# A four-layer convolution and attention kernel: depthwise taps shared between TensorE and VectorE, and token shifts made by products

## The edit

Taps 3 to 8 are computed by VectorE into one tile, which enters the accumulation on TensorE by one product with the centring matrix. ScalarE writes the gaps and the ones of the split tile at the start, and loads its function tables at other places. The arithmetic for the filters' weights and the folding of the batch norms stands later in VectorE's program, and the remainders of images 4 to 7 in chunks 1 to 4 of the loop. In layer 1 the sum of trunk and branch is partly formed in TensorE's accumulation (the second module's first product and cv3 take trunk and hid in turn), and the last activation's factor of 1/6 is applied by ScalarE. The shifted copies come from products of the tokens with a shifted identity, one group of 32 output partitions for each shift, and the evictions are 128 partitions by 512 columns.

```diff
+        PE_TAPS = 3
+
+        def tap_input(p):
+            i, j = divmod(p, 3)
+            return xn_pad[:, :, i:i + H, j:j + W]
+
+        DW_ROWS = 2 * HP - 2
+        dw_part = ln_all[:, 2:4].rearrange("p a n -> p (a n)")[:, 0:DW_ROWS * W].rearrange("p (y x) -> p y x", x=W)
+        dw_part_2 = ln_all[:, 2:4].rearrange("p a n -> p (a n)")[:, 0:2 * HP * W].rearrange("p (b n) -> p b n", b=B2)[:, :, 0:T]
+
+        def tap_rows(p):
+            i, j = divmod(p, 3)
+            return xn_pad[:].rearrange("p b y x -> p (b y) x")[:, i:i + DW_ROWS, j:j + W]
...
-        tok_4 = sb("tok_4", [P, NB * BQ, 4, C])
+        EDGE = 16
+        shifter = sb("shifter", [P, EDGE + P])
...
-        def shifted_half(j, h):
-            t0, t1 = h * P, min((h + 1) * P, T - 4 * j)
-            ch = slice(j * C, (j + 1) * C)
-            src = PS[ch, 2 * h:2 * h + 2, :].rearrange("p k (b t) -> p (k b) t", t=P)
-            return *(u[ch, :, PAD + 4 * j + t0:PAD + 4 * j + t1] for u in (u_hi, u_lo)), src[:, :, 0:t1 - t0]
+        def shifted(i):
+            h, half = divmod(i, 2)
+            cols, bs = slice(PAD + h * P, PAD + (h + 1) * P), slice(half * BQ, (half + 1) * BQ)
+            return u_hi[:, bs, cols], u_lo[:, bs, cols], PS[:, i, :].rearrange("p (b t) -> p b t", t=P)
...
-        TAPS_AT = {b * NCH + k: (j,) for j, (b, k) in enumerate((b, k) for b in range(1, 5) for k in range(TURN_AT))}
+        TAPS_AT = {b * NCH + k: (j,) for j, (b, k) in
+                   enumerate((b, k) for b in range(1, 6) for k in range(TURN_AT) if 1 <= NCH * (b - 1) + k <= 20 and (b, k) != (5, 1))}
+        IMAGE_AT = {1: 4, 2: 5, 3: 6, 4: 7}
...
-        MIX_AT = (4, 7, 8, 9)
+        MIX_AT = (7, 8, 9, 10)
...
-            pool.wait_ge(xn_ready, B2)
-            points = parts[:].rearrange("t q n p r -> t (q n p) r")
-            gaps = points[:, :, 0:3 * STRIP].rearrange("t a (i r) -> t a i r", i=3)[:, :, :, 3 * G:STRIP]
-            nc.gpsimd.memset(gaps, 0.0).then_inc(gaps_zero, 1)
-            nc.gpsimd.memset(points[:, :, 3 * STRIP:LANES], 0.0).then_inc(gaps_zero, 1)
-            pool.wait_ge(gaps_zero, 2)
-            nc.gpsimd.memset(parts[:, :, :, :, ONE_ROW:ONE_ROW + 1], 1.0).then_inc(ones_set, 1)
...
-            for b in range(B):
+            def image_rest(b):
                 pool.wait_ge(img_hi_ready, b + 1)
                 nc.gpsimd.tensor_tensor(img_lo[:, b], img[:, b], img_hi[:, b].bitcast(F32), ALU.subtract).then_inc(img_lo_ready, 1)
+
+            image_rest(0)
+            pool.wait_ge(first_parts, 1)
+            for b in range(1, 4):
+                image_rest(b)
...
+                if q in IMAGE_AT:
+                    image_rest(IMAGE_AT[q])
...
+            nc.gpsimd.memset(shifter[:, 0:EDGE], 0.0).then_inc(shifter_ready, 1)
+            nc.gpsimd.tensor_copy(shifter[:, EDGE:EDGE + P], e_("ident")).then_inc(shifter_ready, 1)
+            pool.wait_ge(conv_ready, 2)
+            nc.gpsimd.memset(q_sel[:], 0.0).then_inc(q_zero, 1)
             nc.gpsimd.memset(val2[:, :, C:C + 1], 1.0).then_inc(ones2_set, 1)
-            nc.gpsimd.memset(q_sel[:], 0.0).then_inc(q_zero, 1)
+            pool.wait_ge(conv_ready, 5)
             for u in (u_hi, u_lo):
-                nc.gpsimd.memset(u[:].bitcast(F32), 0.0).then_inc(shift_zero, 1)
+                nc.gpsimd.memset(u[:, :, 0:PAD].bitcast(F32), 0.0).then_inc(shift_zero, 1)
...
-            V.tensor_tensor(dw_taps, e_("centre").unsqueeze(1).broadcast_to([P, NP, P]),
-                            e_("dw_w").unsqueeze(2).broadcast_to([P, NP, P]), ALU.mult).then_inc(dw_taps_ready, 1)
+            V.tensor_tensor(dw_taps[:, 0:PE_TAPS], e_("centre").unsqueeze(1).broadcast_to([P, PE_TAPS, P]),
+                            e_("dw_w")[:, 0:PE_TAPS].unsqueeze(2).broadcast_to([P, PE_TAPS, P]), ALU.mult).then_inc(dw_taps_ready, 1)
...
+            step(V.tensor_scalar(dw_part, tap_rows(PE_TAPS), e_("dw_w")[:, PE_TAPS:PE_TAPS + 1], None, ALU.mult))
+            for p in range(PE_TAPS + 1, NP):
+                last = V.scalar_tensor_tensor(dw_part, tap_rows(p), e_("dw_w")[:, p:p + 1], dw_part, ALU.mult, ALU.add)
+                if p < NP - 1:
+                    step(last)
+            last.then_inc(dw_part_ready, 1)
...
+            fold_norms()
+            tent_y(0)
+            chosen_weight()
+            tent_y(1)
...
+                if q == 2:
+                    scaled_filters()
...
-                step(hard_swish6(2 + 2 * m, hid[:, 0:T]))
-                V.tensor_tensor(trunk[:], trunk[:], hid[:, 0:T], ALU.add).then_inc(conv_ready, 1)
+                hard_swish6(2 + 2 * m, hid[:, 0:T]).then_inc(conv_ready, 1)
+                if m == 0:
+                    dve.wait_ge(conv_ready, 3)
+                    dve.wait_ge(trunk_read, 1)
+                    V.tensor_tensor(trunk[:], trunk[:], hid[:, 0:T], ALU.add).then_inc(conv_ready, 1)
             batch_norm(5)
             V.scalar_tensor_tensor(cat[:], lin[:], 0.1, lin[:], ALU.mult, ALU.max).then_inc(conv_ready, 1)
-            step(hard_swish6(6, hid[:]))
-            V.tensor_scalar(tA[:], hid[:], 1.0 / 6.0, None, ALU.mult).then_inc(conv_ready, 1)
+            dve.wait_ge(conv_ps, 7)
+            V.tensor_scalar(lin[:], PS[:, 1, :], bn_s[:, 6:7], bn_b[:, 6:7], ALU.mult, ALU.add).then_inc(last_lin, 1)
+            dve.wait_ge(last_lin, 1)
+            V.tensor_scalar(relu3[:], lin[:], 3.0, 0.0, ALU.add, ALU.max).then_inc(last_lin, 1)
+            dve.wait_ge(last_lin, 2)
+            dve.wait_ge(sixth_ready, 1)
+            V.scalar_tensor_tensor(tA[:], relu3[:], 6.0, hid[:], ALU.min, ALU.mult).then_inc(conv_ready, 1)
...
-                            many = [P, BQ, 4, C]
-                            V.tensor_tensor(tok_4[:, n], by_token(tok_c[:])[:, n].unsqueeze(2).broadcast_to(many),
-                                            tok_r[:, n].unsqueeze(2).unsqueeze(3).broadcast_to(many),
-                                            ALU.mult).then_inc(tok_normed, 1)
+                            V.tensor_tensor(by_token(tok_n[:])[:, n], by_token(tok_c[:])[:, n],
+                                            tok_r[:, n].unsqueeze(2).broadcast_to([P, BQ, C]), ALU.mult).then_inc(tok_normed, 1)
...
-            dve.wait_ge(shift_ps, 1)
-            hi, _, src = shifted_half(3, 0)
-            V.tensor_copy(hi, src).then_inc(u_hi_v, 1)
-            for h in range(TH):
-                for j in range(4):
-                    hi, lo, src = shifted_half(j, h)
-                    if (h, j) == (0, 3):
-                        dve.wait_ge(u_hi_v, 1)
-                    else:
-                        dve.wait_ge(u_hi_a, 3 * h + j + 1)
-                    V.tensor_tensor(lo, src, hi.bitcast(F32), ALU.subtract).then_inc(u_lo_ready, 1)
+            for i in range(2 * TH):
+                hi, lo, src = shifted(i)
+                dve.wait_ge(u_hi_ready, i + 1)
+                V.tensor_tensor(lo, src, hi.bitcast(F32), ALU.subtract).then_inc(u_lo_ready, 1)
...
+            A.activation(unread[:, 0:1], idle[:, 0:1], ACT.Sqrt)
+            points = parts[:].rearrange("t q n p r -> t (q n p) r")
+            na = BQ * NB * NP
+            gaps = points[:, :, 0:3 * STRIP].rearrange("t a (i r) -> t a i r", i=3)[:, :, :, 3 * G:STRIP]
+            A.activation(gaps, idle[:, 0:1].unsqueeze(1).unsqueeze(3).broadcast_to([P, na, 3, STRIP - 3 * G]),
+                         ACT.Copy, scale=0.0).then_inc(gaps_zero, 1)
+            A.activation(points[:, :, 3 * STRIP:LANES], idle[:, 0:1].unsqueeze(1).broadcast_to([P, na, LANES - 3 * STRIP]),
+                         ACT.Copy, scale=0.0).then_inc(gaps_zero, 1)
+            act.wait_ge(gaps_zero, 2)
+            A.activation(points[:, :, ONE_ROW], idle[:, 0:1].broadcast_to([P, na]), ACT.Copy).then_inc(ones_set, 1)
...
+            A.activation(unread[:, 1:2], idle[:, 1:2], ACT.Gelu)
...
+            act.wait_ge(last_lin, 1)
+            A.activation(hid[:], lin[:], ACT.Copy, scale=1.0 / 6.0).then_inc(sixth_ready, 1)
...
-                act.wait_ge(shift_ps, h + 1)
-                for j in range(4 if h else 3):
-                    hi, _, src = shifted_half(j, h)
-                    A.activation(hi, src, ACT.Copy).then_inc(u_hi_a, 1)
+            for i in range(2 * TH):
+                hi, _, src = shifted(i)
+                act.wait_ge(shift_ps, i + 1)
+                A.activation(hi, src, ACT.Copy).then_inc(u_hi_ready, 1)
...
-            for p in range(NP):
-                i, j = divmod(p, 3)
-                last = M.matmul(PS[:, 3, :], dw_taps[:, p], xn_pad[:, :, i:i + H, j:j + W], start=(p == 0), stop=(p == NP - 1))
-            last.then_inc(centre_ps, 1)
+            for p in range(PE_TAPS):
+                M.matmul(PS[:, 3, :], dw_taps[:, p], tap_input(p), start=(p == 0), stop=False)
+            keep_clock(1)
+            pe.wait_ge(dw_part_ready, 1)
+            M.matmul(PS[:, 3, :], e_("centre"), dw_part_2, start=False, stop=True).then_inc(centre_ps, 1)
...
-            keep_clock(20, TR)
```

(136 more changed lines are left out.)

8 lines of the change are left out of this document (3 added, 5 removed).

## The computation

```python
# layer 0, deformable convolution of the group-normalised input
x1 = conv_depthwise_3x3(xn, dw_w) + dw_b         # nine taps, one weight per channel and tap
x1 = gelu(layernorm(x1) * ln_g + ln_b)
offset, mask = x1 @ w_off + b_off, softmax(x1 @ w_msk + b_msk)
x = x + (bilinear samples of (xn @ w_in + b_in) at offset, weighted by mask) @ w_out + b_out
# layer 1, convolutions; hswish(v) = v * clip(v + 3, 0, 6) / 6
y = hswish(bn(conv1x1(x)))
for m in range(2):
    y = y + hswish(bn(conv3x3(hswish(bn(conv1x1(y))))))
x = hswish(bn(conv1x1(leaky(bn(concat(conv1x1(y), conv1x1(x)))))))
# layer 2, on tokens t (256 per image): causal linear attention, then spectral filters
t = t + linear_attention(ln(t))
t = t + causal_long_convolution(ln(t), filters chosen by softmax(log_weights + gumbel))
# layer 3: softmax attention, then a top-2 mixture of 8 experts
```

## Where the time went without the edit

| quantity | value |
|---|---|
| median time | 363.76 us |
| time of the profiled execution | 363.75 us |
| span of the profiled execution | 361.6 us |
| mean granted TensorE clock | 0.981 |
| TensorE busy | 329.0 us (91%) |
| VectorE busy | 248.0 us (69%) |
| ScalarE busy | 169.9 us (47%) |
| GpSimd busy | 142.3 us (39%) |
| idle products on TensorE (L1134) | 394 instructions, 51.4 us |
| chain that ended last | TensorE 58%, VectorE 23%, ScalarE 9%, issue 6% |

### One profiled run, no edit

The page is one execution under the profiler, slowest core; times in us unless marked ns, Lnnn a source line. Parts: engine busy times, 40 slices in busy tenths (PEclk is TensorE's granted clock), DMA queues, the critical chain, the costliest instruction groups (busy, mean ns, idle before and its releaser), DMA issues.

```text
span 361.6 us, 6278 instructions
## 1 busy us (share of the span) xinstructions
PE 329.0 (91%) x2286; PEld 222.7 (62%) x2286; DVE 248.0 (69%) x488; ACT 169.9 (47%) x334; POOL 142.3 (39%) x176
## 2 busy tenths in 40 slices
PE   8998598999999899998998887979998999999886
PEld 7477344434444444434444347757997999889876
DVE  4579388879788798878866654363859923465586
ACT  2354746657577575656758520005027303394410
POOL 3507566977558384664969744000000000000000
PEclk9999679999999999999999998999999999999999
DMA  5530200000100004910000013000000000000000
GB/s 176 197 48 2 93 23 1 32 29 3 51 2 32 29 25 83 142 23 0 4 1 2 0 35 132 2 0 1 2 0 2 0 2 2 1 2 0 2 1 29
DMA packets 23711, 10.92 MB, mean 30 GB/s; under 512 B 20929, under 2 KB 21953, under 8 KB 23425
## 3 DMA queue, kind: packets, MB, share of 16 engines
q1 hardware_dynamic: 23681, 10.53, 12.5%
HBM read 8.03 MB, written 2.49 MB: 29 GB/s over the span
## 4 chain that ended last, share of the span: by engine, by line
PE 58%; DVE 23%; ACT 9%; issue 6%; POOL 2%; DMA 1%; DVEq 0%; SPq 0%; ACTq 0%
PE PS L1223 12%; PE PS L1235 8%; PE PS L1430 5%; PE PS L1207 5%; DVE prod L671 4%; PE PS L1134 3%; PE PS L1308 3%; DVE u_lo L851 3%; ACT rows L988 2%; PE PS L1156 2%; PE PS L1300 2%; DVE mhat L664 2%; PE PS L1251 2%; PE PS L1492 2%; PE PS L1529 1%
## 5 line engine op out<-in xcount | busy, mean ns | idle before, releaser
L671 DVE SCALAR_TENSOR_TENSOR prod<-tent_x,PS 128x512 f32<-128x512 f32 (+1 forms) x160 | 92.8, 626 | 2.8 <-PE PS L1223 1.0
L1001 ACT ACTIVATE tent_x<-PS 128x512 f32<-128x512 f32 (+1 forms) x80 | 44.4, 555 | 46.5 <-PE PS L1209 46.0
L486 POOL TENSOR_SCALAR tent_x<-tent_x 128x512 f32<-128x512 f32 (+1 forms) x80 | 45.8, 580 | 40.2 <-ACT tent_x L1001 38.4
L1223 PE MATMUL PS<-mhat_hi,img_hi 64*128 64x512 f32 (+1 forms) x160 | 53.5, 504 | 4.9 <-DVE prod L671 3.8
L1134 PE MATMUL PS<-idle 128*128 128x128 f32 x394 | 51.4, 286 | 1.0 <-POOL idle L457 1.0
L1134 PEld LDWEIGHTS PS<-idle 128*128 128x128 f32 x394 | 49.2, 201 | 3.8 <-issue 2.6
L490 POOL TENSOR_TENSOR mhat_lo<-mhat,mhat_hi 128x512 fp32r<-128x512 f32 (+1 forms) x40 | 47.9, 1197 | 5.2 <-ACT mhat_hi L1008 2.6
L664 DVE SCALAR_TENSOR_TENSOR mhat<-PS,above 128x512 f32<-128x512 f32 (+1 forms) x40 | 25.4, 636 | 27.3 <-PE PS L1209 26.2
L1223 PE MATMUL PS<-mhat_hi,img_lo 64*128 64x512 f32 (+1 forms) x160 | 41.1, 397 | 0.0
L1235 PE MATMUL PS<-prod,deform 128*32 128x512 f32 (+1 forms) x320 | 39.2, 562 | 0.1
L1223 PE MATMUL PS<-mhat_lo,img_hi 64*128 64x512 f32 (+1 forms) x160 | 38.1, 379 | 0.0
(11 more groups left out here) (287 smaller groups left out, 546.6 us busy)
## 6 DMA issues: line engine op xcount, KB each, us to landing
taps<-taps_dram SPq DMA_DIRECT2D x16, 120.0 KB, 4.2
cblock<-cblock_dram SPq DMA_DIRECT2D x1, 1585.5 KB, 6.4
mix<-mix_dram SPq DMA_DIRECT2D x1, 1462.0 KB, 6.2
taps_dram<-taps_half SPq DMA_DIRECT2D x4, 256.0 KB, 2.1
taps_dram<-taps_half SPq DMA_DIRECT2D x4, 224.0 KB, 2.3
deform<-deform_dram SPq DMA_DIRECT2D x1, 788.5 KB, 6.8
img<-m_plus_dram SPq DMA_DIRECT2D x1, 512.0 KB
img<-m_minus_dram SPq DMA_DIRECT2D x1, 512.0 KB
```

The lines of the kernel that those rows point to most:

```text
L486: nc.gpsimd.tensor_scalar(tent, tent, -1.0, 1.0, ALU.mult, ALU.add).then_inc(tent_ready, 1)
L671: V.scalar_tensor_tensor(prod[:, q % 2, 2 * k + half, 0:w], tent_x[:, q % NBUF, half, 0:w], 0.0, PS[:, SUM + 2 * k + half, 0:w], ALU.max, ...
L1001: A.activation(tent_x[:, q % NBUF, half, 0:w], PS[:, REP_X, 0:w], ACT.Abs).then_inc(dist_x_ready, 1)
L1223: last = M.matmul(PS[:, SUM + 2 * k + half, 0:w], image[g, b, k, :], points[g, q % NBUF, 0:w], start=(i == 0), stop=(i == 2))
```

## On the chip

The edit saved 1.6% of the run time.

The kernel after took 357.55 us (median of 4 runs, 356.68 to 358.37), the kernel before beside it 363.52 us (4 runs): ratio 0.9837, 95% interval 0.9808 to 0.9866, 6.0 us faster. Measured again beside the experiments it took 357.05 us (4 runs, 356.72 to 360.13) against 363.68 us (13 runs), ratio 0.9823 (0.9773 to 0.9873). Ratios leave out executions more than 1.5% above the fastest of their kernel; there are two, of 366.04 and 367.08 us, both in the run with the memsets put back.

The account below looks back on a forecast made before the run. The change was taken to act where TensorE waits: prelude, convolution chain and token shifts. From 363.8 us: prelude -5.2, loop +1.3, convolutions -1.2, shifts +2.6, giving 361.3 us, range 356 to 366.

Parts of the forecast that it names:

- the convolutions: Convolution chain: two trunk additions of 0.43 us leave the path and the final scaling is partly hidden, 1.2 us gained.
- The shifts: Token shifts before the spectral products: 5 us freed, 176 fp32 instructions at about 0.045 us cost 7.9, net 2.6 us lost.
- The prelude: Start to first eviction of rows: taps end 3.5 us earlier, but image rounding caps the gain at 5.2 us, not 6.5.
- The loop: Loop after the prelude: filter arithmetic (8 steps in chunk 2) and four image remainders come back there, 1.3 us lost.

## Looking back

### Why the prediction came out as it did

The prediction gave 361.3 us (range 356 to 366); 357.55 was measured. It had the direction; its gain of 2.5 us was less than half of the 6.0. Two steps failed: it put the gain from moving GpSimd's memsets at nothing, where they were worth 2.85 us, and it sized the products that make the shifted copies at nearly twice their cost, a loss of 2.6 us where 1.03 was gained. Together that is 6.5 us. That the time still lies in the range is luck: smaller gains and losses that it had not counted, 2.05 us of them at the end of the kernel, took back 3.6 us of it in the profiled execution; without them the sum would have been 354.8 us.

**The main cause of the measured gain**, the largest that a run shows by itself, is where GpSimd's memsets stand. In the kernel before, those of q_sel, u_hi and u_lo ran when layer 1 began, and VectorE's relu beside one took 2.15 us instead of 0.29; TensorE, idle for 1.86 us meanwhile, then worked at a granted clock of 0.50 (1.2 GHz) for part of the first 3x3 convolution. Moved alone, in the kernel before, they take the convolutions of layer 1 from 28.60 to 25.75 us, and the whole from 363.68 to 362.33; put back alone, in the kernel after, they cost 3.7 us there, and the whole change is worth 0.3% (362.97 us) instead of 1.8%. The prediction counted 1.2 us for the convolutions (two trunk additions of 0.43 off the path, the scaling partly hidden). That held: 1.07 us. But it passed over the 2.85 us of the memsets, though the row of a 2.15 us relu among others of 0.29 was in the trace. The Trainium skill, "GPSIMD Engine Reference", section "Specifications", states that GpSimd shares its SBUF interfaces with VectorE, with contention for VectorE instructions in a 2-port perf mode or with two SBUF inputs. The traces agree in that the two engines contend: the relu reads SBUF alone and was held until the memset ended, while the operation before it, from PSUM, took its 0.55 us. An operation with two SBUF inputs was not held by a memset: the one right behind the relu took 0.43 us beside the memset of u_lo, as it does elsewhere.

**The shifts: the term that was mis-sized.** The copies shifted by 4, 8 and 12 tokens come from 176 instructions of TensorE. The prediction saw rightly that narrow evictions of u_lo hardly count, because TensorE is busy nearly throughout, and that these instructions stand on the path. It took 0.045 us for each, 7.9 us, and so a loss of 2.6 (7.9 less the 5 that it saw free is 2.9; it gives no reason for the rest). They took 4.2 us, 0.024 each, and the stretch is 1.03 us shorter; with the old shifts put back alone it is 13.72 us again instead of 12.69. The guess came from products with 128-column weights, 0.11 us each. What it missed is that four instructions for four groups of 32 output partitions run side by side: such a set with 128 columns of data takes 0.11 us, as long as one idle product of 128 columns, and the short ones, of 4 to 12 columns, take 0.010 us each. This term was 3.6 us off.

**The prelude.** The forecast was that the taps end 3.5 us earlier (3.05 in the profiled execution) and that the images, whose stores SyncE starts at 13.3 us whatever ScalarE does, then cap the gain at 5.2 us, at 29.8. The eviction came at 30.37, 4.59 us gained; idle products of TensorE that ended at 29.88 had been left out of account. The cap is real: with all nine taps back on TensorE the projection was ready at 9.75 instead of 12.24 and the stores still started at 13.32; and in three more traces with six taps on VectorE the rows were transposed by 28.94 at the latest, yet ScalarE, with the images to round first, read them at 30.12 to 30.22. With nine taps on TensorE the taps were read 3.0 us later than in these three and the eviction came 1.7 to 1.8 us later. What the prelude gained beside the taps (table loads, the split free of GpSimd) no run tests by itself.

**The loop.** 1.3 us were to come back, for the filter arithmetic and the image remainders; it was 1.8. Without the arithmetic this changed by 0.2 us at most, so the cause given is not shown. The remainder operations of GpSimd beside VectorE (a product of 144 columns took 0.72 instead of 0.31 us) are argued, not tested.

**The attention stretch** took 0.37 us more than before (28.06 against 27.69); nothing was foreseen there, and the cause is open.

**The end.** Nothing was foreseen here, and the profiled execution lost 2.05 us of the gain: 44 idle products at a lower clock took 6.62 instead of 4.99 us, and 0.42 behind them, where the clock stood at 0.50 for 3.4 us more. It does not come in every execution: in another one with the same code there the 44 products took 4.99 us. Whether the change makes such falls likelier is open: the one at the 44 products came in three of six traces with the changed code and in neither of two without it, but over all runs beside the experiments the mean granted clock was 0.976 to 0.985 in the kernel after and 0.976 to 0.986 in the kernel before.

### What to carry to other kernels

Look for the single row that is many times longer than its like, even where the change seems to leave it alone: a relu of 2.15 us among others of 0.29 was worth more than the arithmetic that was moved. A memset on GpSimd is not free because GpSimd is idle; put it where VectorE has nothing to read from SBUF, such as beside a long run of TensorE. Ask of a faster step what the next wait will be: here a transfer that another queue starts at a fixed time took two fifths of what the faster taps gave. And when small products go to different groups of output partitions, do not price them one by one.

### What the runs showed of the hardware

- VectorE's tensor_scalar from SBUF to SBUF waited for the end of GpSimd's memset: 2.16 us beside a memset of 2.01 us that began in the same 10 ns (216.75), and 2.97 us for 4 columns beside a memset of 3.00 us in the prelude of the kernel before. A scalar_tensor_tensor with two SBUF inputs (0.43 us for 256 columns) and a tensor_reduce of 4 columns (0.16 us) ran beside such memsets and were not held.
- With a tensor_tensor of GpSimd beside them, casts of 432 columns took 0.80 us instead of 0.39, and subtractions 1.01 instead of 0.61; reads from PSUM (0.60 us for 432 columns) did not change. This too has the form of a hold: in the records of the kernel before both casts ended 0.24 us behind the end of the GpSimd instruction that ran when they began, and both subtractions 0.46 to 0.47 us.
- TensorE ran fp32 instructions with 32-column weights, sent in turn to four groups of 32 output partitions, at 27 ns each with 128 columns of data (0.11 us for four) and at 10 ns each with 4 to 12 columns.
- The granted clock fell to 0.50 (1.2 GHz of 2.4) for 3.4 to 7 us at about 300 us, in three of eight traces and not at the same instruction; TensorE had been busy for 99% or more of the 30 us before.
- At the start of the loop the low clock lasted 10.2 us in five traces and 13.6 or 13.7 in three. Between two traces of the kernel before with the same code up to there, the 3.4 us more cost 1.3 us; with the changed code they show no price (43.82 us from the first eviction to the first residual, against 43.50 to 43.84 in four traces with 10.2 us).
